# DLRM tower on one core: the batch in pieces of 256, 256 and 512 rows, every field gathered

**Trace summary.** One profiled execution on the slowest core, in us unless ns is written; L12 is line 12 of the kernel. 1 busy time (PEld: TensorE's weight loads), 2 busy tenths in 40 slices (PEclk: granted clock), 3 DMA queues, 4 the chain that ended last, 5 costly groups with the idle time before them and its releaser, 6 DMA issues.

```text
span 481.0 us, 5679 instructions
## 1 busy us (share of the span) xinstructions
PE 447.9 (93%) x2336; PEld 169.1 (35%) x2336; DVE 332.3 (69%) x319; ACT 36.6 (8%) x47; POOL 214.1 (45%) x228
## 2 busy tenths in 40 slices
PE   0779899979799999999999999999999999999996
PEld 0455333333333333333333333333333333324442
DVE  2673888766588878878778888788788788891000
ACT  1112100000000010000000000000000000000222
POOL 5777777777777777777777750000000000000000
PEclk9959999999899999999999999999999999999998
DMA  7951112221222222222222210000000000000000
GB/s 217 273 163 29 27 47 50 49 48 27 50 47 50 49 49 49 48 54 66 47 53 50 48 45 22 23 22 23 24 0 1 0 1 0 1 0 2 0 0 0
DMA packets 15029, 21.10 MB, mean 44 GB/s; under 512 B 4999, under 2 KB 5767, under 8 KB 15004
## 3 DMA queue, kind: packets, MB, share of 16 engines
q1 hardware_dynamic: 7836, 13.39, 9.4%
q0 software_dynamic: 7168, 7.35, 7.8%
HBM read 20.73 MB, written 0.00 MB: 43 GB/s over the span
## 4 chain that ended last, share of the span: by engine, by line
PE 78%; POOL 6%; DVE 5%; issue 4%; DMA 3%; SPq 2%; ACT 1%; ACTq 0%; DVEq 0%
PE banks L555 42%; PE row_sums L516 21%; POOL gathered L287 6%; PE banks L573 4%; PE banks L581 3%; DMA fields<-in_tbl 3%; PE banks L504 2%; PE banks L494 2%; PE banks L475 1%; PE row_sums L573 1%; DVE one_hot L380 1%; DVE products L440 1%; DVE products L442 1%; DVE products L437 1%; PE row_sums L485 1%
## 5 line engine op out<-in xcount | busy, mean ns | idle before, releaser
L437 DVE TENSOR_TENSOR products<-banks,fields 128x1024 f32<-128x1024 f32 x240 | 278.3, 1218 | 72.2 <-PE banks L555 72.0
L555 PE MATMUL banks<-fields,kernels 64*128 64x512 f32 x1024 | 245.2, 610 | 2.2 <-DVE products L442 1.1
L287 POOL DMA_INDIRECT gathered<-in_tbl,ids_sb x224 | 213.9, 955 | 70.6 <-issue 67.1
L555 PEld LDWEIGHTS banks<-fields,kernels 64*128 64x128 f32 x1024 | 90.6, 187 | 148.4 <-DVE products L437 76.3
L516 PE MATMUL row_sums<-products,selector 128*32 128x512 f32 x992 | 119.3, 598 | 0.4 <-DVE products L442 0.4
L516 PEld LDWEIGHTS row_sums<-products,selector 128*32 128x32 f32 x992 | 25.8, 109 | 85.1 <-issue 43.8
L475 PE MATMUL banks<-one_hot,table_parts 125*128 125x512 f32 x64 | 22.2, 494 | 20.0 <-DVE table_parts L367 12.3
L380 DVE TENSOR_SCALAR one_hot<-fields,one_hot_row_sb 125x1024 fp32r<-125x1024 int32 x32 | 22.5, 756 | 18.7 <-PE banks L475 10.5
L318 ACT ACTIVATE fields<-banks 128x1024 f32<-128x1024 f32 x14 | 14.3, 1024 | 250.4 <-PE banks L504 250.4
L475 PEld LDWEIGHTS banks<-one_hot,table_parts 125*128 125x128 f32 x64 | 13.5, 233 | 27.5 <-DVE table_parts L367 12.3
L504 PE MATMUL banks<-identity_sb,gathered 128*128 128x128 f32 x112 | 16.8, 298 | 5.9 <-DMA gathered<-in_tbl,ids_sb 5.9
(11 more groups left out here) (25 smaller groups left out, 43.9 us busy)
## 6 DMA issues: line engine op xcount, KB each, us to landing
kernels<-in_kernel_stream SPq DMA_DIRECT2D x32, 256.0 KB, 2.7
gathered<-in_tbl,ids_sb POOLq DMA_INDIRECT x224, 2.4
fields<-in_ids_t SPq DMA_DIRECT2D x4, 512.0 KB
fields<-in_tbl SPq DMA_DIRECT2D x4, 250.0 KB
fields<-in_w_top SPq DMA_DIRECT2D x1, 512.0 KB, 9.9
fields<-in_w_rows SPq DMA_DIRECT2D x1, 512.0 KB, 12.7
w_top_sb<-in_w_top SPq DMA_DIRECT2D x1, 512.0 KB
ids_sb<-in_ids SPq DMA_DIRECT2D x1, 128.0 KB, 2.1
```

The lines of the kernel that those rows point to most:

```text
L287: nc.gpsimd.indirect_dma_start(gathered[:, slot, t, EMB * odd:EMB * (odd + 1)], None, tables[field], bass.IndirectOffsetOnAxis(ap=ids_sb[: ...
L437: nc.vector.tensor_tensor(products[:, buffer_of(g, half), slot:slot + 2, :], inner[:, :, :], second, ALU.mult).then_inc(product_ready, 1)
L555: last = matmul(bank_pair(FILL_OF_STEP[k])[:, chunk, :], kernels[rows, load % KERNEL_SLOTS, at:at + P], fields[rows, moving_pair, cols], s ...
```

**Timings so far.**

| what | value |
| --- | --- |
| median of three runs | 483.04 us |
| the profiled execution's own time | 482.88 us |
| its span in the trace | 481.0 us |
| TensorE busy | 447.9 us (93%) |
| VectorE busy | 332.3 us (69%) |
| GpSimd busy | 214.1 us (45%) |
| look-up matmuls (64), busy | 22.2 us |
| the 14 takes (112 transpositions), busy | 16.8 us |
| mean of one weight load of the steps | 187 ns |
| start of the first gather | 3.10 us |
| from 432 us to the end: head only | 49 us |

**Computes.**

```python
e = jnp.stack([tbl_0[ids[:, 0]], ..., tbl_31[ids[:, 31]]], axis=1)   # 1024 x 32 x 64
p, q = e[:, rows, :], e[:, cols, :]          # rows, cols = triu_indices(32, k=1)
pij = jnp.einsum('bpe,dpe,bpd->bp', p, kernel, q)                    # 1024 x 496
z = pij @ W.T + b                                                    # 1024 x 256
h = jnp.concatenate([z, dense_ctx], axis=1)
h = jnp.maximum(h @ W_top1 + b_top1, 0.0)
h = jnp.maximum(h @ W_top2 + b_top2, 0.0)
y = h @ W_top3
```

**Patch.** The batch is worked off in three pieces of 256, 256 and 512 rows. In each piece, all 16 pairs are gathered, taken and multiplied in turn, with the same order of units, and the pair kernels are read from HBM again. The one-hot look-ups, their tables and their index rows are gone; all 32 fields are gathered. The gather buffer has 8 slots of four 128-row tiles instead of 4 slots of eight. In the 256-row pieces a step takes the two units of a group together, so a VectorE product covers 128x1024 elements as before. Reductions are made in batches of 4,096 product columns (four groups of a quarter, two groups of the half), three steps behind the batch's last step. The first twelve pairs are taken one by one; later ones four at a time (quarters) or two at a time (half). The head's first half waits for the first two pieces, its second half for the last.

```diff
-PAIR_ORDER = (15, 13, 14, 12, 11, 10, 9, 8, 7, 6, 5, 4, 3, 2, 1, 0)
-LOOKED_UP_PAIRS = (15, 14)
-LOOKUP_FIELDS = (31, 30, 29, 28)
-GATHERED_PAIRS = [m for m in PAIR_ORDER if m not in LOOKED_UP_PAIRS]
-ONE_HOT_ROWS = 1000
-ONE_HOT_TILES = 8
-ONE_HOT_PARTS = ONE_HOT_ROWS // ONE_HOT_TILES
-ONE_HOT_SLOTS = 4
-TABLE_SLOTS = 3
-GATHER_SLOTS = 4
+PAIR_ORDER = tuple(range(FPAIRS - 1, -1, -1))
+PIECES = ((0, 256), (256, 256), (512, 512))
...
-        TILE_PAIRS.append([("lone", _a, _b), ("lone", _c, _d)])
+        TILE_PAIRS.append([("lone", _c, _d), ("lone", _a, _b)])
...
+    for _q, _units in enumerate(sorted(TILE_PAIRS[2 * _g:2 * _g + 2], key=lambda units: (len(units), units[0][2]))):
+        for _i, _unit in enumerate(_units):
             GROUP_UNITS[-1].append((len(UNITS), 2 * _q + _i))
             UNITS.append(_unit)
...
-LOADS = len(UNITS) // UNITS_A_LOAD
+LOADS_A_PIECE = len(UNITS) // UNITS_A_LOAD
+LOADS = len(PIECES) * LOADS_A_PIECE
 LOAD_COLS = UNITS_A_LOAD * P
 KERNEL_SLOTS = 8
-PRODUCT_BUFFERS = 4
+GATHER_SLOTS = 8
 BANK_PAIRS = 3
-EARLY_PAIRS = 7
-STEPS = [(u, half, slot, g) for g in range(GROUPS) for u, slot in GROUP_UNITS[g] for half in range(HALVES)]
-def first_step(m):
-    return min(k for k, step in enumerate(STEPS) if m in UNITS[step[0]][1:])
-def last_step_of(g, half):
-    return max(k for k, step in enumerate(STEPS) if step[3] == g and step[1] == half)
+BANK_COLS = 2 * HALF
...
+def group_steps(g, width):
+    alone = width == HALF
+    fulls = [(u, slot) for u, slot in GROUP_UNITS[g] if UNITS[u][0] == "full"]
+    lones = [(u, slot) for u, slot in GROUP_UNITS[g] if UNITS[u][0] == "lone"]
+    steps = []
+    for members in (fulls, lones):
+        steps += [[member] for member in members] if alone else [members] if members else []
+    return steps
+STEPS = [(piece, g, members) for piece, (_, _width) in enumerate(PIECES) for g in range(GROUPS)
+         for members in group_steps(g, _width)]
+BATCH_COLS = 8 * HALF
+LAG = 3
+BATCHES = []
+for _piece, (_, _width) in enumerate(PIECES):
+    _size = BATCH_COLS // (4 * _width)
+    BATCHES += [(_piece, list(range(_g, min(_g + _size, GROUPS)))) for _g in range(0, GROUPS, _size)]
+BATCH_OF_GROUP = {(piece, g): b for b, (piece, groups) in enumerate(BATCHES) for g in groups}
+BATCH_END = [max(k for k, step in enumerate(STEPS) if BATCH_OF_GROUP[step[0], step[1]] == b)
+             for b in range(len(BATCHES))]
+REDUCE_AFTER = {}
+for _b, _end in enumerate(BATCH_END):
+    REDUCE_AFTER.setdefault(min(_end + LAG, len(STEPS) - 1), []).append(_b)
...
+CELL = 2 * HALF
+CELLS = 8
+CELL_OF_GROUP, CELL_FREE = {}, {}
+_next, _holder = 0, [-1] * CELLS
+for _piece, (_, _width) in enumerate(PIECES):
+    for _g in range(GROUPS):
+        _count = 4 * _width // CELL
+        _cells = range(_next, _next + _count)
+        CELL_OF_GROUP[_piece, _g] = _next
+        CELL_FREE[_piece, _g] = max(_holder[c] for c in _cells)
+        for _c in _cells:
+            _holder[_c] = BATCH_OF_GROUP[_piece, _g]
+        _next = (_next + _count) % CELLS
...
+GATHERS = [(piece, m) for piece in range(len(PIECES)) for m in PAIR_ORDER]
+EARLY_PAIRS = 12
+TAKES = []
+for _piece, (_, _width) in enumerate(PIECES):
+    _at = 0
+    while _at < FPAIRS:
+        _count = 1 if _piece == 0 and _at < EARLY_PAIRS else BANK_COLS // _width
+        TAKES.append((_piece, sorted(PAIR_ORDER[_at:_at + _count])))
+        _at += _count
+TAKE_OF_PAIR = {(piece, m): k for k, (piece, pairs) in enumerate(TAKES) for m in pairs}
+TAKES_BEFORE_STEP, TAKES_BEFORE_SUMS = {}, {}
+for _k, (_piece, _pairs) in enumerate(TAKES):
+    _first = min(first_step(_piece, m) for m in _pairs)
+    if _piece == 0 and len(_pairs) == 1:
+        if _k > 0:
+            TAKES_BEFORE_STEP.setdefault(max(0, _first - 1), []).append(_k)
+    else:
+        TAKES_BEFORE_SUMS.setdefault(max(k for k in REDUCE_AFTER if k < _first), []).append(_k)
...
-            for n, m in enumerate(GATHERED_PAIRS):
+            for n, (piece, m) in enumerate(GATHERS):
                 slot = n % GATHER_SLOTS
                 if n >= GATHER_SLOTS:
-                    pool.wait_ge(filled, filled_count(FILL_OF_TAKE[GATHERED_PAIRS[n - GATHER_SLOTS]]))
+                    pool.wait_ge(filled, FILL_OF_TAKE[TAKE_OF_PAIR[GATHERS[n - GATHER_SLOTS]]] + 1)
+                first, width = PIECES[piece]
                 for odd in range(2):
                     field = 2 * m + odd
-                    for t in range(B_TILES):
-                        column = t * FIELDS + field
+                    for t in range(width // P):
+                        column = (first // P + t) * FIELDS + field
...
+            def copy_take(k):
+                piece, pairs = TAKES[k]
+                act.wait_ge(filled, FILL_OF_TAKE[k] + 1)
+                nc.scalar.activation(fields[:, pairs[0]:pairs[-1] + 1, columns_of(piece)],
+                                     take_of_filled(FILL_OF_TAKE[k], piece, len(pairs)), ACT.Copy
+                                     ).then_inc(take_copied, 1)
...
+            for k, (piece, g, members) in enumerate(STEPS):
+                cols = columns_of(piece)
+                width = PIECES[piece][1]
+                count = len(members)
+                kind, m, n = UNITS[members[0][0]]
+                _, last_m, last_n = UNITS[members[-1][0]]
+                slot = members[0][1]
+                inner = bank_pair(FILL_OF_STEP[k])[:, :, 0:count * width].rearrange("p c (u w) -> p u c w", w=width)
+                if CELL_FREE[piece, g] >= 0:
+                    dve.wait_ge(batch_reduced, CELL_FREE[piece, g] + 1)
+                dve.wait_ge(filled, FILL_OF_STEP[k] + 1)
                 if kind == "full":
-                    second = fields[:, n:n + 1, cols].to_broadcast([P, 2, HALF])
-                    nc.vector.tensor_tensor(products[:, buffer_of(g, half), slot:slot + 2, :], inner[:, :, :],
-                                            second, ALU.mult).then_inc(product_ready, 1)
+                    made = product_tiles(piece, g, slot, 2 * count)
+                    if count == 1:
+                        second = fields[:, n:n + 1, cols].to_broadcast([P, 2, width])
+                        nc.vector.tensor_tensor(made, inner[:, 0, :, :], second, ALU.mult).then_inc(product_ready, 1)
+                    else:
+                        if n == last_n:
+                            second = fields[:, n:n + 1, cols].unsqueeze(2)
+                        else:
+                            second = fields[:, n:last_n + 1:last_n - n, cols].unsqueeze(2)
+                        nc.vector.tensor_tensor(made.rearrange("p (u c) w -> p u c w", c=2), inner[:, :, :, :],
+                                                second.to_broadcast([P, 2, 2, width]), ALU.mult
+                                                ).then_inc(product_ready, 1)
                 else:
-                    nc.vector.tensor_tensor(products[EMB:P, buffer_of(g, half), slot, :], inner[EMB:P, 0, :],
-                                            fields[EMB:P, m, cols], ALU.mult)
-                    nc.vector.tensor_tensor(products[0:EMB, buffer_of(g, half), slot, :], inner[0:EMB, 1, :],
-                                            fields[0:EMB, n, cols], ALU.mult).then_inc(product_ready, 1)
-            dve.wait_ge(dense_loaded, 16 * 4)
-            for half in range(HALVES):
-                add_last_sums(half)
+                    made = product_tiles(piece, g, slot, count)
+                    between = max(last_m - m, 1)
+                    nc.vector.tensor_tensor(made[EMB:P], inner[EMB:P, :, 0, :],
+                                            fields[EMB:P, m:last_m + 1:between, cols], ALU.mult)
+                    nc.vector.tensor_tensor(made[0:EMB], inner[0:EMB, :, 1, :],
+                                            fields[0:EMB, n:last_n + 1:between, cols], ALU.mult
+                                            ).then_inc(product_ready, 1)
...
+            def take(k):
+                piece, pairs = TAKES[k]
+                first, width = PIECES[piece]
+                fill = FILL_OF_TAKE[k]
                 wait_bank_pair(fill)
-                pe.wait_ge(pair_gathered[n % GATHER_SLOTS], 16 * 2 * B_TILES * (n // GATHER_SLOTS + 1))
-                for t in range(B_TILES):
-                    last = nc.tensor.transpose(flat_bank_pair(fill)[:, P * t:P * (t + 1)],
-                                               gathered[:, n % GATHER_SLOTS, t, :], identity_sb[:, :])
+                for m in reversed(pairs):
+                    n = GATHERS.index((piece, m))
+                    slot = n % GATHER_SLOTS
+                    rows = sum(PIECES[p][1] for p, _ in GATHERS[slot:n + 1:GATHER_SLOTS])
+                    pe.wait_ge(pair_gathered[slot], 16 * 2 * (rows // P))
+                    for t in range(width // P):
+                        at = (m - pairs[0]) * width + P * t
```

(212 more changed lines are left out.)

129 lines of the change are left out of this document (14 added, 115 removed).

**Estimate beforehand.** Gather arrival was to bound the kernel until the half's tenth pair at 267 us, then TensorE: 135 us for 98 tiles, 6 us takes and lone units, 49 us head, 457 us; plus 7 and 2, 466 us, range 454 to 481.

**After the run.** Faster: a run takes 3.1% less time than it did.

The changed kernel takes 467.6 us (median of four runs, 467.41 to 468.04); the kernel before, beside it, 482.4 us. The ratio is 0.9694, 95% interval [0.9673, 0.9716]: 14.8 us faster. The profiled run has a span of 466.2 us, against 481.0 us.

A forecast was written before the change was run, and what follows sets the result against it.

The forecast's parts named there:

- a quarter of the batch needs 4 gathers for a pair, not 16: Early stage: full-speed work begins on a quarter of the batch after 4 gathers (5 us) per pair, not 16 (20 us).
- The look-ups' 22 us of matmuls: TensorE's early work: the change removes 22 us of look-up matmuls, while adding 32 gathers, two pairs' worth.
- weight loads would show: 256-column passes of the quarters: half-exposed loads cost about 48 us, less some 15 us of waits, 499 us; slower overall 0.10.
- 1.25 us a gather: GpSimd's gathers: each issue takes 0.955 us plus about 0.30 us between issues.
- the tightest point is the tenth pair there: In the half: TensorE runs into the gathers; 208 at 1.255 us from 3.1 us, plus 2.35 us to land, 267 us.
- finish the two quarters near 220 us: End of the first two pieces: TensorE done with both quarters near 220 us, then running into the half's gathers.
- 26 there: Half, at the tenth pair: about 26 of its 124 tiles done, leaving 98 tiles at 1.37 us, 135 us.
- the few per cent added for what such a sum leaves out: Whole forecast: 7 us added to 457 us, as the old main stretch ran about 3 per cent over such a sum.

**Why the prediction was right.**

The forecast was 466 us in a range of 454 to 481 us; 467.6 us was measured.

- **The main cause: pairs of fields arrive sooner for the work that they allow, because a quarter of the batch needs 4 gathers for a pair, not 16.** The forecast had this as its main reason, and it holds. The first step matmul comes at 27.5 us instead of 55.2 us, and by 150 us the changed kernel has run the like of 302 of the 1,024 step matmuls, the old one 232. When every second gather was left out, so that pairs came twice as fast with TensorE's work unchanged, the changed kernel took 450.0 us, 17.6 us less. With all fields gathered but the batch in one piece, the old kernel took 519.6 us; the changed one took 473.4 us in two halves and 467.6 us in two quarters and a half. The changed code in one piece was not run, so what the rest of the rewrite does early on is not shown apart.
- **The look-ups' 22 us of matmuls are not what was gained.** The forecast named them as removed, beside the earlier start, without saying what they were worth. Left out of the old kernel alone, with constants in the place of their fields, they brought 3.7 us (478.1 us beside 481.8 us): TensorE waited instead, 27.8 us for gathers where it had waited 5.9 us. Replaced by gathers in the old kernel, without the cut, they cost 37.8 us (519.6 us). Dropping them is possible because the cut makes gathered pairs arrive soon enough, and the total of idle time, equal before and after (33 and 34 us), hides that trade.
- **Narrow passes at full pace.** The forecast feared that weight loads would show behind 256-column passes, for 499 us, and took them to be hidden. They are: a round of steps and reductions takes 5.52 us in the quarters and took 5.5 us before, though weight loads are under way for 222.8 us instead of 169.1 us. The Trainium skill (TensorE: Matmul & The Clock Gate, section LDWEIGHTS (loading the stationary operand)) puts a load at its number of columns over 1.2 in ns, from which 107 ns is an estimate for 128 columns. The traces agree as far as they show it: eight loads in a row, each ahead of its transposition, took 0.86 us, 107 ns apiece, though the transpositions' own pace could set that too. The loads of a step come in pairs of 64 rows each, and a pair shows as 0.19 us together in the old kernel, less than a pass of 0.21 us (half of the 0.43 us from one pair of 512 columns to the next).
- **GpSimd's pace.** The forecast took 1.25 us a gather from the old trace, and so it stayed (0.94 us and 0.30 us between), although the core's mean DMA traffic went from 44 to 77 GB/s. The Trainium skill (DMA: Bandwidth & Descriptors, section SWDGE vs HWDGE vs iDMA) has GpSimd compute the descriptors in software; a pace that other traffic doesn't move fits with that, but no run here shows what GpSimd does inside an issue.
- **The step that failed: "the tightest point is the tenth pair there", at 267 us.** The forecast let TensorE finish the two quarters near 220 us and then run out of gathered pairs in the half, at its tenth pair. There was no wait at it: TensorE is busy all of 260 to 300 us. The waits that mattered came before. One was unforeseen, in the first quarter: its last four pairs are one take, which stood 2.46 and 3.14 us for the last gathers until 84 us. The other was small, 1.82 us for the half's sixth pair at 234 us. GpSimd's pause of 10.3 us, for a buffer that the take at 132 us frees, was not foreseen either; it put off every later gather. The half's first steps came at 229 us instead of 220 us, so its pairs were there in time even though they were gathered later. It was close: the tenth pair's last gather was issued at 271.8 us and, by 0.94 us of issue and the 2.35 us that another took to land, stood there at some 275 us (an estimate), 2 us ahead of its take at 276.95 us.
- **Luck in the total.** At 267 us TensorE had 24 steps of the half behind it, where the forecast counted 26 there, so the sum went on from nearly the right state. But that state came from quarters that ended 9 us late, not from a wait at the tenth pair: two errors, an end of the quarters that was too early and a wait that was not there, made up for each other. From there both lead over nearly the same steps at the same 5.5 us a round, and the few per cent added for what such a sum leaves out covered the rest. With the first quarter's last four pairs taken one by one the kernel took 464.1 us, the two quarters ended some 6 us sooner, and a new wait of 2.36 us appeared at 249 us, at the half's eighth pair: a limit of the kind that the forecast looked for exists, just behind the one that binds.
- **What of the lead was given back.** At 150 us the changed kernel is ahead by 70 step matmuls and by 62 reduction matmuls (540 narrow ones, the like of 270, against 208): 23 us at full pace, 5.5 us for 16 of each. 14.8 us of it are left at the end. The traces show where most of it went. After 150 us there are 80 transpositions to do instead of 64 (11.1 us instead of 8.7 us). Behind the wait of 1.82 us at 234 us, in a stretch with a mean clock of 0.91 (220 to 240 us), reductions and steps took 1.29 and 5.13 us, where the run with the last four pairs taken singly had 1.07 and 3.75 us. At 415.5 us TensorE has nothing left to do but wait 2.13 us for the products of the last lone units, with 2.67 us for reductions behind it instead of 1.92 us; the old kernel's waits there were 0.29 and 0.36 us. And the head, counted from its first matmul, runs 48 us instead of 47 us. That sums to some 9 us, and what stays open is under 1 us.

**What to carry to other kernels.**

Where work on a pair of inputs waits for the later of the two, let a small slice of the batch go through all pairs first: the time to the first full load of the engine shrinks with the slice, and the order of work stays. Before counting removed work as a gain, ask whether it ran in time that the engine would have spent waiting; equal totals of idle time before and after don't tell. And make the last takes of the first slice as fine as the first ones: a take of several inputs waits for the last of them.

**What the runs showed of the hardware that was not expected.**

A wait can cost more than its length. In the changed kernel, behind the waits near 80 and 84 us, 32 reduction matmuls took 3.57 us (1.86 us elsewhere). Two rows from the chain of work that ended last (start, length):

```profile
85.12 3.57 PE row_sums L514 x32
92.06 1.86 PE row_sums L514 x32
```

The granted clock is 1.00 (2.4 GHz) in most windows of 20 us and 0.83 as the mean of 80 to 100 us, so TensorE ran part of that stretch at the lower level of 1.2 GHz after it had stood idle. Not every wait did this: behind one of 2.49 us at 35 us the clock stayed at 1.00 and the next reductions took 1.94 us. In the old kernel with every field gathered in one piece, which waited 72 us for gathers, the mean clock was 0.943 over the whole run, against 0.983 in the kernel after.
